# The last stage of a cross-attention and expert kernel: first batch's up tiles moved into the second choice, the first choice cut into four pieces, and the last attention tiles sooner

**Profiler page.** The page is one execution under the profiler, slowest core; times in us unless marked ns, Lnnn a source line. Parts: engine busy times, 40 slices in busy tenths (PEclk is TensorE's granted clock), DMA queues, the critical chain, the costliest instruction groups (busy, mean ns, idle before and its releaser), DMA issues.

```text
span 1051.4 us, 17330 instructions
## 1 busy us (share of the span) xinstructions
PE 1027.9 (98%) x5409; PEld 849.5 (81%) x5409; DVE 807.3 (77%) x1420; ACT 555.8 (53%) x1314; POOL 673.9 (64%) x563
## 2 busy tenths in 40 slices
PE   9999999998999999999999999999999999999996
PEld 7878877777888888888888888888888888887884
DVE  3563355469997988797889878887987797789986
ACT  3032113257766666665567566655765665665420
POOL 1186237768876887678678767876786687584300
PEclk9999999999999999999999999999999999999998
DMA  8746963996383746456372828274655547250013
GB/s 306 215 125 231 322 206 98 377 349 209 132 295 103 261 143 223 157 207 238 126 259 101 319 85 293 101 260 146 221 181 188 207 152 262 99 161 11 2 41 120
DMA packets 85658, 197.99 MB, mean 188 GB/s; under 512 B 10561, under 2 KB 43369, under 8 KB 70385
## 3 DMA queue, kind: packets, MB, share of 16 engines
q1 hardware_dynamic: 83072, 181.73, 50.0%
q10 hardware_dynamic: 2544, 15.73, 3.7%
HBM read 161.78 MB, written 35.65 MB: 188 GB/s over the span
## 4 chain that ended last, share of the span: by engine, by line
PE 75%; DVE 10%; DMA 7%; POOL 4%; issue 1%; ACT 1%; SPq 1%; ACTq 0%; DVEq 0%
PE banks L1683 22%; PE banks L1684 21%; PE banks L1685 21%; PE banks L1829 5%; PE banks L1808 3%; PE banks L1809 2%; DMA values_dram<-parts 2%; DMA raw<-in_L_xattn_Wkv_dram 2%; DMA k_raw<-keys_dram 2%; DVE stats L1238 1%; POOL w_l L600 1%; PE banks L1708 1%; DMA keys_dram<-parts 1%; DMA raw<-in_L_xattn_Wq_dram 1%; DVE xo L1163 1%
## 5 line engine op out<-in xcount | busy, mean ns | idle before, releaser
L1683 PE MATMUL banks<-wo_h,xo 128*128 128x512 f32 x512 | 203.9, 398 | 0.0
L600 POOL TENSOR_TENSOR qT_l<-parts,qT_h 128x512 fp32r<-128x512 f32 x128 | 165.5, 1299 | 56.9 <-ACT qT_h L827 56.8
L1684 PE MATMUL banks<-wo_l,xo 128*128 128x512 f32 x512 | 200.0, 391 | 0.0
L1685 PE MATMUL banks<-wo_h,xo 128*128 128x512 f32 x512 | 199.5, 390 | 0.0
L1683 PE MATMUL banks<-xo,w_h 128*128 128x512 f32 x448 | 176.8, 395 | 1.9 <-DVE parts L1288 1.9
L1684 PE MATMUL banks<-xo,w_h 128*128 128x512 f32 x448 | 174.9, 390 | 0.0
L1685 PE MATMUL banks<-xo,w_l 128*128 128x512 f32 x448 | 174.3, 389 | 0.0
L600 POOL TENSOR_TENSOR xo<-sT,xo 128x512 fp32r<-128x512 f32 (+1 forms) x72 | 102.6, 1425 | 69.3 <-ACT xo L827 69.3
L1163 DVE TENSOR_TENSOR xo<-banks,xo 128x512 fp32r<-128x512 f32 (+1 forms) x156 | 100.8, 664 | 32.2 <-ACT xo L827 31.7
L1683 PEld LDWEIGHTS banks<-wo_h,xo 128*128 128x128 f32 x512 | 96.1, 188 | 23.2
L1685 PEld LDWEIGHTS banks<-wo_h,xo 128*128 128x128 f32 x512 | 96.2, 188 | 21.0
(11 more groups left out here) (145 smaller groups left out, 2270.4 us busy)
## 6 DMA issues: line engine op xcount, KB each, us to landing
xo<-x_dram SPq DMA_DIRECT2D x105, 1024.0 KB, 6.3
x_dram<-xo ACTq DMA_DIRECT2D x14, 1024.0 KB, 12.4
values_dram<-parts SPq DMA_DIRECT2D x64, 128.0 KB, 3.0
keys_dram<-parts SPq DMA_DIRECT2D x32, 256.0 KB, 5.0
k_raw<-keys_dram SPq DMA_DIRECT2D x32, 256.0 KB, 4.9
raw<-in_L_xattn_Wo_dram SPq DMA_DIRECT2D x8, 1024.0 KB, 8.1
v_raw<-values_dram SPq DMA_DIRECT2D x64, 128.0 KB, 3.6
raw<-in_L_xattn_Wkv_dram SPq DMA_DIRECT2D x7, 1024.0 KB, 7.0
```

Source lines behind the costliest of these rows:

```text
L600: return nc.gpsimd.tensor_tensor(dst, src, high_part.bitcast(F32), ALU.subtract)
L1683: mm(dst, stat[0], mov[0], start=start, stop=False)
L1684: mm(dst, stat[0], mov[1], start=False, stop=False)
L1685: return mm(dst, stat[1], mov[0], start=False, stop=stop)
```

**Old kernel.**

| what | value |
|---|---|
| median of 3 runs | 1053.06 us (1051.8 to 1053.72) |
| the profiled execution | 1053.65 us |
| its span | 1051.4 us, 17330 instructions |
| busy PE / DVE / ACT / POOL | 1027.9 / 807.3 / 555.8 / 673.9 us |
| PE / DVE / ACT / POOL busy from 1000 to 1010 us | 9.88 / 9.17 / 2.47 / 0.00 us |
| from 1010 to 1020 us | 9.22 / 9.83 / 1.79 / 1.01 us |
| from 1020 to 1030 us | 9.58 / 5.95 / 2.39 / 0.00 us |
| from 1030 to 1040 us | 4.49 / 7.33 / 1.38 / 0.00 us, granted TensorE clock 0.81 |
| from 1040 to 1052 us | 8.14 / 6.22 / 0.02 / 0.00 us, granted TensorE clock 0.87 |

**Task.**

```python
def reference(x, ctx, Wq, bq, Wkv, bkv, Wo, bo, router_w, router_b, A, Bm):
    x = x + xattn(layernorm(x), ctx, Wq, bq, Wkv, bkv, Wo, bo)   # softmax(q k / sqrt(128)) v, then @ Wo + bo
    flat = layernorm(x).reshape(2048, 512)
    probs = softmax(flat @ router_w.T + router_b)                # 8 experts
    topv, topi = top_k(probs, 2)
    gates = topv / sum(topv)
    w = zeros(2048, 8).at[arange, topi].add(gates)
    h = einsum('nd,erd->ner', flat, A)                           # 8 experts of rank 16
    out = einsum('ner,eor->no', h * w[:, :, None], Bm) * (8.0 / 16)
    return x + out
```

**Modification.** The lists of steps are new. O6 and O7 are issued sooner by TensorE. The choice of batch 0 is cut in four (R first choice, S second choice, G gates, M products) and stands between the last tiles n and f on VectorE. The up tiles e0 to e5 are issued after the last down product, and e6 and e7 after H1. Ten of the sixteen tiles e are copied by ScalarE from PSUM to one of four slots in SBUF and added into y by GpSimd; VectorE adds the other six. Tiles e use three PSUM banks in turn. Some scratch of the second choice lies in a PSUM bank; one attention product writes to other banks than before. The diff is cut to its core; left out are declarations, the same renaming of `ring` to `banks` in other lines, and the calls of the pieces.

```diff
@@ -80,16 +80,20 @@
 
 
 TENSOR_TAIL = parse(
-    "PV0 A PV1 O0 f0 f1 router O1 O2 f2 D0 D1 f3 Bm PV2 D2 f4 O3 D3 f5 O4 D4 PV3 O5 f6 f7 D5 D6 f8 D7 f9 f10 O6 O7 "
-    "H0 D8 e0 e1 D9 f11 e2 e3 D10 f12 D11 f13 e4 D12 f14 e5 D13 f15 D14 D15 e6 e7 H1 e8 e9 e10 e11 e12 e13 e14 e15")
+    "PV0 A PV1 O0 f0 f1 router O1 O2 f2 D0 D1 f3 Bm PV2 D2 f4 O3 D3 f5 O4 D4 PV3 O5 f6 f7 D5 O6 D6 f8 O7 D7 f9 f10 D8 "
+    "f11 D9 f12 D10 f13 D11 f14 D12 f15 D13 H0 D14 D15 e0 e1 e2 e3 e4 e5 H1 e6 e7 e8 e9 e10 e11 e12 e13 e14 e15")
+COPIED = (0, 1, 2, 3, 4, 5, 6, 7, 9, 12)
+LATE_BANKS = (0, 1, 6)
+CHOICE_BANK = 3
+COPY_SLOTS = 4
 VECTOR_TAIL = parse(
     "y6 max2 y7 olow0 n0 n1 sadd3 A olow1 O0 peak2 st4 max3 router sum2 f0 n2 inv2 st5 O1 n3 f1 pturn2 st6 st7 cb4 "
     "f2 O2 peak3 n4 olow2 sum3 f3 n5 inv3 n6 Bm n7 f4 pturn3 st8 O3 O4 f5 st9 st10 st11 cb8 olow3 n8 f6 f7 O5 st12 "
-    "st13 n9 n10 f8 R0 O6 G0 O7 st14 f9 H0 n11 st15 cb12 e0 e1 f10 f11 n12 n13 e2 f12 e3 f13 n14 n15 f14 e4 e5 f15 "
-    "R1 e6 G1 e7 H1 e8 e9 e10 e11 e12 e13 e14 e15")
+    "st13 n9 n10 f8 O6 O7 st14 st15 cb12 f9 n11 f10 n12 f11 n13 f12 n14 R0 f13 n15 S0 f14 G0 M0 f15 H0 "
+    "R1 S1 G1 M1 H1 e8 e10 e11 e13 e14 e15")
 SCALAR_TAIL = parse(
     "ohigh0 half3 A mswap2 ohigh1 vhigh1 f0 router exp2 sswap2 f1 phigh2 f2 mswap3 ohigh2 exp3 f3 f4 sswap3 Bm "
-    "phigh3 f5 ohigh3 f6 f7 f8 f9 G0 f10 H0 f11 f12 f13 f14 f15 G1 H1")
+    "phigh3 f5 ohigh3 f6 f7 f8 f9 f10 f11 f12 f13 G0 f14 f15 H0 e0 e1 G1 e2 e3 e4 e5 H1 e6 e7 e9 e12")
 
 
 def start_order():
...
@@ -216,6 +216,19 @@
 
 
         banks = ctx.enter_context(nc.psum_tensor("banks", [P, RING + 4, 512], F32))
+        def choice(batch):
+
+            tiles, rows = ({}, {})
+            for n, name in enumerate(("lg", "lg2", "sel1", "sel2", "mark", "both1")):
+                shared = batch > 0 and name in ("lg2", "sel2", "mark", "both1")
+                mem = banks[:, CHOICE_BANK, :] if shared else parts[:, 2, :]
+                tiles[name] = mem[:, n * ETILES * E:(n + 1) * ETILES * E].rearrange("p (t e) -> p t e", e=E)
+            for n, name in enumerate(("m1", "m2", "top", "diff", "whole", "gate1", "gate2")):
+                mem = banks[:, CHOICE_BANK, :] if batch > 0 and name in ("m1", "whole", "gate1") else parts[:, 2, :]
+                rows[name] = mem[:, 7 * ETILES * E + n * ETILES:7 * ETILES * E + (n + 1) * ETILES]
+            both = parts[:, 2, 6 * ETILES * E:7 * ETILES * E].rearrange("p (t e) -> p t e", e=E)
+            return tiles, rows, both
+
         ring, att, turn = banks[:, 0:RING, :], banks[:, RING:RING + 2, :], banks[:, RING + 2:RING + 4, :]
         att_s = att.rearrange("p n (b q) -> p n b q", b=2)
         expert_mem = banks[:, :, 0:3 * FN].rearrange("p n (k f) -> p n k f", f=FN)
...
@@ -267,9 +281,17 @@
                 ring_tail += [name + (0,), name + (1,)]
         pos = {name: n for n, name in enumerate(ring_start)}
         FIRST_UNIT = len(ring_start)
-        tail_slot = {name: n % 2 for n, name in enumerate(ring_tail)}
-        ring_counted = [name for name in ring_tail if name[0] != "O"]
-        pos.update({name: FIRST_UNIT + n for n, name in enumerate(ring_counted)})
+        n_late = ring_tail.index(("e", 0))
+        tail_slot = {name: n % 2 if n < n_late else LATE_BANKS[(n - n_late) % len(LATE_BANKS)]
+                     for n, name in enumerate(ring_tail)}
+        slot_before, slot_user = {}, {}
+        for name in ring_tail:
+            slot_before[name] = slot_user.get(tail_slot[name])
+            slot_user[tail_slot[name]] = name
+        copy_no = {("e", t): n for n, t in enumerate(COPIED)}
+        ring_counted = [name for name in ring_tail if name[0] != "O" and name not in copy_no]
+        ring_written = [name for name in ring_tail if name[0] != "O"]
+        pos.update({name: FIRST_UNIT + n for n, name in enumerate(ring_written)})
         emptied_at = {name: FIRST_UNIT + n + 1 for n, name in enumerate(ring_counted)}
         n_small = {name[0]: n + 1 for n, name in enumerate(name for name in SCALAR_TAIL if name[0] in ("A", "router", "Bm"))}
 
@@ -292,6 +314,14 @@
             stored[kv_slot[m]] = kv_free[m] + (32 if name[0] == "V" else 16)
             kv_value.append(stored[kv_slot[m]])
 
+        def value_place(u, c, i, early=False):
+
+            if early and c == 0:
+                return att[:, i, :]
+            if isinstance(u, int) and u == NU - 2 and c == 1:
+                return ring[:, 2 + i, :]
+            return turn[:, i, :]
+
         def chunk_of(part, c):
 
             return part[:, 2 * c:2 * c + 2, :].rearrange("p n q -> p (n q)")
...
@@ -579,7 +605,10 @@
             duo(NKV - 1, 1)
             load_values(NKV - 1, UNITS - 1, NU - 1)
             for t in range(TILES):
-                sp.wait_ge(ring_emptied, pos["e", t] + 1)
+                if ("e", t) in copy_no:
+                    sp.wait_ge(tile_added, copy_no["e", t] + 1)
+                else:
+                    sp.wait_ge(ring_emptied, emptied_at["e", t])
                 sp.dma_start(out_rows[t * P:(t + 1) * P, :], y[:, t, :]).then_inc(out_stored, 16)
             sp.wait_ge(out_stored, 16 * TILES)
 
@@ -818,6 +847,10 @@
             probs_low(NU - 1, 1)
             root("f", TILES - 8)
             root("f", TILES - 4)
+            for t in COPIED:
+                m = copy_no["e", t]
+                pool.wait_ge(tile_copied, m + 1)
+                nc.gpsimd.tensor_tensor(y[:, t, :], parts[:, 3 + m % COPY_SLOTS, :], y[:, t, :], ALU.add).then_inc(tile_added, 1)
 
 
         @block.scalar
...
@@ -1141,20 +1174,27 @@
                     tile_high(name)
                 elif kind == "A":
                     act.wait_ge(ring_filled, n + 1)
-                    high(fw_h[:, :, 0:ER], ring[:, tail_slot[name], :].rearrange("p (c n) -> p c n", c=KC)).then_inc(small_high, 1)
+                    high(fw_h[:, :, 0:ER], banks[:, tail_slot[name], :].rearrange("p (c n) -> p c n", c=KC)).then_inc(small_high, 1)
                 elif kind == "router":
                     act.wait_ge(ring_filled, n + 1)
-                    high(fw_h[:, :, ER:FN], ring[:, tail_slot[name], 0:KC * E].rearrange("p (c n) -> p c n", c=KC)).then_inc(small_high, 1)
+                    high(fw_h[:, :, ER:FN], banks[:, tail_slot[name], 0:KC * E].rearrange("p (c n) -> p c n", c=KC)).then_inc(small_high, 1)
                 elif kind == "Bm":
                     act.wait_ge(ring_filled, n + 1)
-                    high(bm_h, ring[:, tail_slot[name], :]).then_inc(small_high, 1)
+                    high(bm_h, banks[:, tail_slot[name], :]).then_inc(small_high, 1)
+                elif kind == "e":
+                    m = copy_no[name]
+                    if m >= COPY_SLOTS:
+                        act.wait_ge(tile_added, m - COPY_SLOTS + 1)
+                    act.wait_ge(ring_filled, n + 1)
+                    act.copy(parts[:, 3 + m % COPY_SLOTS, :], banks[:, tail_slot[name], :]).then_inc(tile_copied, 1)
                 elif kind == "G":
                     act.wait_ge(gate_diff, name[1] + 1)
+                    diff = choice(name[1])[1]["diff"]
                     nc.scalar.activation(diff, diff, ACT.Exp).then_inc(gate_exp, 1)
                 else:
                     for c in range(2):
                         act.wait_ge(ring_filled, pos["H", name[1], c] + 1)
-                        high(hwT_h[:, name[1], c * 512:(c + 1) * 512], ring[:, tail_slot["H", name[1], c], :]).then_inc(hw_high, 1)
+                        high(hwT_h[:, name[1], c * 512:(c + 1) * 512], banks[:, tail_slot["H", name[1], c], :]).then_inc(hw_high, 1)
 
 
         @block.vector
...
@@ -1549,47 +1589,58 @@
             def over(v):
                 return v.unsqueeze(2).broadcast_to([P, ETILES, E])
 
-            def first_max(values, peak, sel):
-                chain(nc.vector.tensor_reduce(peak, values, AX, ALU.max))
-                chain(nc.vector.tensor_tensor(mark, values, over(peak), ALU.is_ge))
+            def first_max(batch, values, peak, sel):
+                tiles, rows, _ = choice(batch)
+                mark, top = tiles["mark"], rows["top"]
+                chain(nc.vector.tensor_reduce(rows[peak], tiles[values], AX, ALU.max))
+                if peak == "m2":
+                    nc.vector.tensor_tensor(rows["diff"], rows["m2"], rows["m1"], ALU.subtract).then_inc(gate_diff, 1)
+                chain(nc.vector.tensor_tensor(mark, tiles[values], over(rows[peak]), ALU.is_ge))
                 chain(nc.vector.tensor_tensor(mark, mark, rev[:].unsqueeze(1).broadcast_to([P, ETILES, E]), ALU.mult))
                 chain(nc.vector.tensor_reduce(top, mark, AX, ALU.max))
-                chain(nc.vector.tensor_tensor(sel, mark, over(top), ALU.is_equal))
+                chain(nc.vector.tensor_tensor(tiles[sel], mark, over(top), ALU.is_equal))
 
             def router_choice(batch):
+                tiles = choice(batch)[0]
                 dve.wait_ge(experts_filled, (batch + 1) * ETILES)
```

(87 more changed lines are left out.)

**Predicted.** The prediction took the last stage as bound by VectorE and the last normalised tile's serial path, not matmuls alone; 2.5 + 0.5 + 0.6 + 1.3 = 4.9 us gained, giving 1048.2 us, range 1045.0 to 1051.5.

**After the run.** New time over old: 0.9958, so close to no change.

The changed kernel took 1047.97 us, median of 12 runs (1045.05 to 1053.29), beside 1053.37 us for the kernel before (1051.8 to 1055.49): ratio 0.9958, 95% interval 0.9944 to 0.9973. So it is faster by 4.4 us by this ratio, between 2.8 and 5.9 us. The two medians differ by 5.4 us, inside that interval: where executions are of two kinds, a median hangs on how many of each kind there are.

What follows compares the result with a forecast made beforehand.

Steps and rivals of the forecast that it cites:

- The clock should then hold: Last stage, TensorE: six up tiles fill its idle stretch at the second choice, so late matmuls follow each other every 0.23 us.
- the choice's 5 us gap: TensorE's idle 5.00 us during the second choice, until 1037.28 us; six of the moved up tiles were to fill it.
- The term ahead of the choice: Ahead of the second choice: little won, as the first choice stands between the last four splits; last down product 1.3 us sooner.
- The tail: Last eight up tiles to the last sum: 6.5 us in place of 9.1 us, 2.5 us won.
- The 0.5 us for faster transposes: Transposes behind the second choice, ahead of the last up tiles: faster on TensorE, about 0.5 us won.
- the 3.0 us: After the second choice's last product: 2.5 us from the last eight up tiles and 0.5 us from faster transposes.
- strongest counter-case: Last stage: choice pieces delay the last splits some 3 us net, GpSimd's adds hold ordered stores; about 1056 us; slower 0.08.
- The 0.6 us for the sum that no longer stands between choice and gates: Second choice on VectorE: with no up-tile sum between choice and gates, 0.6 us won.
- the earlier attention product in the opening: Opening of the last stage: the earlier attention product is swallowed by VectorE's queue; nothing in the sum.

**Why the prediction was right in the sum and wrong in its terms.**

The prediction said 1048.2 us, 4.9 us less than before, from four terms; the median came to 1047.97 us. That the two agree so well is in part luck: the executions lie about two values, 1046.82 and 1051.69 us, and the terms are off in both directions. Counted from the last sum of the units before, the last stage took 85.05 us in the trace before, 87.0 us in the changed kernel's trace, where the clock fell to half, and 81.4 us in the changed kernel with TensorE's waits ahead of the last five normalised tiles filled by twenty transposes that nothing reads, where it held at 1.00. The terms, as differences to the kernel before:

| stretch | forecast | clock fell | clock held |
|---|---|---|---|
| opening of the stage, to the sum of O5 | 0 | 0.0 | 0.0 |
| from there to the start of the second choice | -1.3 us | +2.4 us | -2.9 us |
| second choice, to its last product | -0.6 us | -0.6 us | +0.2 us |
| last product to the end of the last sum | -3.0 us | -2.3 us | -2.3 us |
| last sum to the end of the span | 0 | +2.4 us | +1.3 us |
| sum | -4.9 us | +1.9 us | -3.6 us |

1. **The main cause of the gain**: the work ahead of the second choice became less, up tiles fill the choice, and the last tiles go through three banks. Six up tiles with their sums no longer stand ahead of the choice, and the last attention sums come before the first choice, which lets the last four tiles be normalised sooner. Where the clock holds, the second choice starts 26.7 us after the sum of O5 in place of 29.6 us, and the last sum ends 9.2 us after the choice's last product in place of 11.4 us. With only the up tiles moved and shared out and the waits filled the kernel took 1049.06 us (ratio 0.9964), with all moves and the waits filled 1047.24 us (ratio 0.9947).

2. **The step that failed: "The clock should then hold".** The prediction looked for the clock only in the choice's 5 us gap, and put what it might do ahead of the choice at nothing. Behind the gap it was right: the gap was filled, and from 1036 to 1042 us the granted clock is 1.00 (0.51 in the kernel before). But the same move of the up tiles took the matmuls away that had stood between the last normalised tiles. In the changed kernel's trace TensorE waits 0.45, 0.21, 0.21 and 1.06 us between 1008.8 and 1016.5 us, and then its granted clock is 0.50, the lower of its two levels (1.2 GHz for 2.4 GHz), until 1033.5 us. A down product's matmul then follows the last after 0.21 us in place of 0.11 us, and the second choice starts 31.9 us after the sum of O5 in place of 26.7 us with the waits filled. Five of twelve executions were of this kind (granted clock over the span 0.991 to 0.995, median 1051.69 us), seven were not (0.998 to 1.000, median 1046.82 us). Twenty transposes that nothing reads, in those waits, brought all six executions to 1046.51 to 1048.33 us. With only the up tiles moved and shared out all ten executions had a granted clock of 0.984 to 0.991, and with the same twenty transposes all eight had 0.997 to 0.999. Why some executions of one program fall and others do not is not shown. So the measured median is a mixture, not the 4.9 us that the sum stood for. The Trainium skill's page "TensorE: Matmul & The Clock Gate", section "A second HAM failure mode: psum-queue depth-cycling", tells of short idles between groups of matmuls, frequent enough that the clock swings between its two levels. On that, this trace agrees in part: no wait ahead of the fall was above 1.06 us, but the clock fell once and rose once, and did not swing.

3. **The term ahead of the choice was too small.** The prediction gave it 1.3 us, since the first choice would stand between the last four splits. What that costs was not measured alone; against it stands that the sum of the last attention tile came at 1005.37 us in place of 1011.57 us, 6.2 us sooner, of which 3.15 us is the trace's earlier arrival in the stage. Where the clock holds, the second choice starts 2.9 us sooner after the sum of O5, 1.3 us of it by the up tiles' move.

4. **The tail was put right for the last up tiles and wrong around them.** From the first matmul of tile 8 to the last sum's end it is 6.5 us, for 9.1 us before, just as forecast. The prediction put all of it down to the clock, but the clock alone does not bring that pace: in the kernel before with its 5 us wait filled, the last four tiles came 0.91 us apart at a granted clock of 1.00, through two PSUM banks, and through three banks, in the changed kernel with waits filled and two of GpSimd's adds given back, the last eight sums, all on VectorE again, came 0.70 us apart. Over seven steps that is some 1.5 us of the 2.6 us, an estimate; the number of banks alone was not changed in any run. The 0.5 us for faster transposes did not come: they took 1.09 us in place of 2.11 us, but up tiles 6 and 7 now stand behind them, and tile 8 starts 2.7 us after the choice's last product in place of 2.4 us. That leaves 2.3 us of the 3.0 us. What the prediction put at nothing in its sum is the store behind the last sum. Before, the span ended 2.4 us after the last sum; now 4.8 us after it, and 3.75 us with the clock held. GpSimd adds ten tiles of 1.26 us in a row, the stores are issued in the order of the tiles, and at that pace the eighth add, that of tile 7, ends at 1042.2 us, so that nine tiles of 262 KB are left for the end; the stores then run at 370 GB/s (from 1043 to 1045.4 us), beside 180 GB/s in the kernel before from 1040 to 1049 us. With two of GpSimd's late adds given back to VectorE the end still came 3.66 us after the last sum (1047.36 us), so those two alone do not hold it; with all sixteen sums on VectorE it came 2.5 us after, but the kernel took 1050.46 us: five sums then stand in the choice, and behind it the clock fell to half until about 1042.3 us. The prediction had the held stores only in its strongest counter-case ("GpSimd's ten adds, 13 us in a row, hold the ordered stores"), as one of two causes of about 1056 us. The 0.6 us for the sum that no longer stands between choice and gates did not come where the clock held (+0.2 us): one operation of the choice took 1.10 us in place of 0.23 us beside a GpSimd add.

5. **Right**: the earlier attention product in the opening is swallowed by VectorE's queue. From the last sum of the units before to the sum of O5 it is 34.98 us before and 34.97 us after.

6. **What stays open.** The traces give 3.6 us for a held clock and a loss of 1.9 us for a fallen one, and yet the medians differ by 5.4 us. Two things stand between. The traced execution of the kernel before had a clock of 0.997; 35 more of that kernel had 0.992 to 0.997, median 0.994, and those at 0.994 or less took 1053.77 us in the median, those above 1052.24 us. So most executions of the kernel before probably lost more to the clock than its trace shows, but none of them was traced. And the traces reach the stage between 962.4 and 968.1 us, by differences that arise in the opening, which the change does not touch. How much each adds was not measured. Nor was a held clock alone in the kernel before: with its 5 us wait filled by forty transposes it took 1051.40 us (ratio 0.9987), and in the trace the clock still fell at 1036 us, behind three short waits. Its five executions with a granted clock of 0.998 to 1.000 took 1051.16 us in the median, the seven such executions of the changed kernel 1046.82 us. So some 4.3 us of the gain stand at like granted clocks over the span, an estimate from executions that were not timed together.

**What to carry to other kernels.**

Moving work off a crowded stretch can take away what kept TensorE busy between its waits: with the up tiles alone moved the kernel was slower (1055.84 us), because one wait of 1.64 us was followed by 20 us at half clock, and filled waits made the same order faster than before (1049.06 us). After such a move read the granted clock by stretches and over several executions, not the busy share, which is highest where the clock is at half. Where tiles go through banks in turn, count the banks before giving the pace to the clock: 0.91 us a tile through two banks and 0.70 us through three, both at a granted clock of 1.00. Where outputs are stored in order, look at what the slow engine holds back: the span ended 2.4 to 2.5 us after the last sum where VectorE made all sums, and 3.7 to 4.8 us after it where GpSimd's adds held earlier tiles. To have the slow engine's tiles done before the quick engine's begin would follow from this, but no run here had it: with eight adds GpSimd still ended 0.6 us behind VectorE's first late sum.

**What the runs showed of the hardware.**

- The granted clock fell to half for 17 us behind waits of at most 1.06 us each, in the one trace of the changed kernel; with the up tiles alone moved and the waits filled two waits of 1.10 and 0.98 us were left, and the clock held at 1.00. So the longest wait alone does not tell whether it falls. The kernel before waited 5.00 us in one piece and was at half for some 6 us in its trace. The granted clocks over the span differ between executions of one program (0.991 to 1.000 in the changed kernel).
- An operation of VectorE on 64 elements took 1.10 us in place of 0.23 us when it started 0.3 us behind a GpSimd add (1027.62 and 1027.33 us with filled waits); it reads two operands in SBUF, and it ended at 1028.72 us, just behind the first of nine adds that take 11.74 us together (1027.33 + 1.30 = 1028.63 us). Its neighbours in the choice, which have an operand in PSUM, took 0.22 us beside the same add. With all sums on VectorE, and none on GpSimd, the same operation took 0.23 us. The Trainium skill's page "SBUF — State Buffer", section "Summary: rules for kernel authors", says that of a VectorE instruction with two SBUF inputs and a GpSimd instruction that reads SBUF the later one blocks until the first ends. These rows agree.
- Between the traces of these kernels, one each, whose steps ahead of the last stage are the same, the start of that stage differs by up to 5.7 us (962.41 to 968.07 us). The difference arises in the opening: the steps from 280 us on to the last stage take the same time in each.
